# Two of eight experts computed for every token, the other six still by gathered rows

### What is the reference?

```python
top_p, top_i = jax.lax.top_k(probs, TOP_K)            # 2 of 8 experts per token
top_p = top_p / jnp.sum(top_p, -1, keepdims=True)
...
cap = int(np.ceil(N * TOP_K / N_EXP * CAP_F))          # 640
keep = within < cap
...
exp_in = padded_tokens.reshape(N_EXP, cap, H)
act = jax.nn.gelu(jnp.einsum('ech,ehf->ecf', exp_in, moe_w1), approximate=False)   # 128 -> 512
exp_out = jnp.einsum('ecf,efh->ech', act, moe_w2).reshape(N_EXP * cap, H)          # 512 -> 128
weighted = exp_out * padded_probs[:, None]
moe = jnp.zeros((N, H)).at[padded_ids].add(weighted)
return hidden_after_attn + moe.reshape(S, B, H)
```

### What was edited?

Experts 0 and 1 are computed for all 2048 tokens in eight dense blocks (2 experts x 4 blocks of 512 tokens), from the transposed tokens that ScalarE now also writes as fp32r; VectorE makes their low parts. The gate, set to zero where a token is past the expert's 640 places, is applied on VectorE as the result is added to the residual stream on the chip. Experts 2 to 7 keep gather and scatter, 30 indirect DMAs of each kind in a layer instead of 40. `sums` starts from zeros and holds only what those six add; at the end both layers load it back, VectorE adds it to the stream, and the last layer stores that. One list, `expert_order`, fixes the order of the work on PE, ACT and DVE; the first dense blocks stand ahead of the ranking and between its parts. The places of an expert are found and handed to GpSimd in two parts, three blocks and two.

```diff
+DE = 2
...
+        def expert_order():
+
+            yield "all_first", (0,)
+            yield "all_first", (1,)
+            yield "all_second", (0, 0)
+            yield "tables", ()
+            yield "all_second", (0, 1)
+            yield "bases", ()
+            yield "all_first", (2,)
+            yield "place", (DE, 0)
+            yield "all_second", (1, 0)
+            yield "place", (DE, 1)
+            yield "all_second", (1, 1)
+            yield "keep", ()
+            yield "all_evict", (0,)
+            yield "all_evict", (1,)
+            yield "all_first", (3,)
+            for u in range(2):
+                yield "place", (DE + 1 + u, 0)
+                yield "all_second", (2 + u, 0)
+                yield "place", (DE + 1 + u, 1)
+                yield "all_second", (2 + u, 1)
+                yield "all_evict", (2 + u,)
+            yield "turn", (DE,)
+            yield "all_first", (4,)
+            yield "low", (DE,)
+            for e in range(DE, E):
+                d = e + 4 - DE
+                yield "first", (e, 0)
+                yield "first", (e, 1)
+                if e + 2 < E:
+                    yield "split", (e + 2,)
+                yield "second", (e, 0)
+                yield "evict", (e, 0)
+                if e + 3 < E:
+                    yield "place", (e + 3, 0)
+                if e + 1 < E:
+                    yield "turn", (e + 1,)
+                if d < 4 * DE:
+                    yield "all_second", (d, 0)
+                if e + 1 < E:
+                    yield "low", (e + 1,)
+                yield "second", (e, 1)
+                yield "evict", (e, 1)
+                if e + 3 < E:
+                    yield "place", (e + 3, 1)
+                if d < 4 * DE:
+                    yield "all_second", (d, 1)
+                    yield "all_evict", (d,)
+                if d + 1 < 4 * DE:
+                    yield "all_first", (d + 1,)
+
+        first_no, evict_no = {}, {}
+        for step in expert_order():
+            for names, no in ((("first", "all_first"), first_no), (("evict", "all_evict"), evict_no)):
+                if step[0] in names:
+                    no[step[1]] = len(no)
+        FIRSTS, EVICTS, GE = len(first_no), len(evict_no), E - DE
...
+                zeros = mask_row[:, 0:C].unsqueeze(1).broadcast_to((P, NT, C))
+                sp.dma_start(of_tiles(sums_d[0:B * T]), zeros).then_inc(s_m0, 16)
...
+                sp.wait_ge(s_sum, 16 * SB * GE * (m + 1))
+                    sp.dma_start(back[:, TB * c:TB * c + TB], of_tiles(sums_d[T * c:T * c + T])).then_inc(s_back[c], 16)
...
-            if stages[-1] in "DF":
-                sp.wait_ge(s_sum, 16 * SB * E * (gqa_no[stages[-1]] + 1))
             for c in range(B):
                 if stages[-1] in "DF":
-                    src = sums_d[T * c:T * c + T].rearrange("(p t) c -> p (t c)", t=4)
-                    sp.dma_start(out[c].rearrange("(p t) c -> p (t c)", t=4), src).then_inc(s_out, 16)
-                    continue
-                if stages[-1] in "AC":
+                    sp.wait_ge(s_half, 8 * gqa_no[stages[-1]] + 4 + c + 1)
...
                 def gather(e):
-                    k, u = E * m + e, (E * m + e) % 3
-                    pool.wait_ge(s_idx, k + 1)
-                    if k >= 3:
-                        pool.wait_ge(s_ye, 2 * (k - 2))
+                    k = GE * m + e - DE
+                    if e >= DE + 3:
+                        pool.wait_ge(s_ye, EVICTS * m + evict_no[e - 3, 1] + 1)
                     for h, (b0, nb) in enumerate(HALVES):
+                        pool.wait_ge(s_idx, 2 * k + h + 1)
                         for i in range(b0, b0 + nb):
-                            pool.indirect_dma_start(xg[u][:, i], None, rows_d,
-                                                    bass.IndirectOffsetOnAxis(take_at[:, e, i:i + 1], 0)).then_inc(s_xg[u][h], 16)
+                            pool.indirect_dma_start(xg[k % 3][:, i], None, rows_d,
+                                                    bass.IndirectOffsetOnAxis(take_at[:, e, i:i + 1], 0)).then_inc(s_xg[k % 3][h], 16)
...
-                for e in range(3):
+                for e in range(DE, DE + 3):
                     gather(e)
-                for e in range(E):
+                for e in range(DE, E):
                     scatter(e)
                     if e + 3 < E:
                         gather(e + 3)
...
+                def layer1(step, cols, high, low_, x_high, x_low):
+                    for j in range(HB):
+                        n = HB * (FIRSTS * m + first_no[step]) + j
+                        if n >= 3:
+                            pe.wait_ge(s_hid, n - 2)
+                        o, fs = psum[n % 3][:, 0:cols], slice(P * j, P * j + P)
+                        mm(o, high[:, fs], x_high, start=True, stop=False)
+                        mm(o, high[:, fs], x_low, start=False, stop=False)
+                        mm(o, low_[:, fs], x_high, start=False, stop=True).then_inc(s_fps, 1)
+
+                def all_first(d):
+
+                    e, c = divmod(d, B)
+                    pe.wait_ge(s_wlow, E * m + e + 1)
+                    pe.wait_ge(s_xTl, 4 * no + c + 1)
+                    layer1((d,), T, wd_high[e], wd_low[e], xTh[:, c], xTl[:, c])
+
+                def all_second(d, half):
+
+                    bank = 6 if d in (1, 3) else 5
+                    if half == 0:
+                        pe.wait_ge(s_sw2[d // B], 16 * (E // 2 * m + 1))
+                        pe.wait_ge(s_hid, HB * (FIRSTS * m + first_no[d,] + 1))
+                        take(bank, s_ye, EVICTS * m + evict_no[d,] + 1)
+                    for i in (2 * half, 2 * half + 1):
+                        for j in range(HB):
+                            ins = mm(psum[bank][:, P * i:P * i + P], dhid[d % 2][:, j, P * i:P * i + P], w2d[d // B][:, j],
+                                     start=(j == 0), stop=(j == HB - 1))
+                    if half:
+                        ins.then_inc(s_yps, 1)
...
-                    turned(t + 2, 2)
+                    turned(t + 2, 2, split=True)
...
+                    V.tensor_scalar(keep, counts[:, 0:P], float(CAP), None, ALU.is_le).then_inc(s_kept, 1)
+                    dve.wait_ge(s_kturn, m + 1)
+                    tt(dgate, gate[:, :, 0:DE], psum[7][:, 0:P].rearrange("p (t e) -> p t e", e=E)[:, :, 0:DE], ALU.mult).then_inc(s_dgate, 1)
...
+                def all_evict(d):
+                    e, c = divmod(d, B)
+                    bank = 6 if d in (1, 3) else 5
+                    dve.wait_ge(s_yps, EVICTS * m + evict_no[d,] + 1)
+                    for i in range(TB):
+                        k = TB * c + i
+                        ins = V.scalar_tensor_tensor(out=x[:, k], in0=psum[bank][:, P * i:P * i + P], scalar=dgate[:, k, e:e + 1],
+                                                     in1=x[:, k], op0=ALU.mult, op1=ALU.add)
+                        if i < TB - 1:
+                            mark(ins)
+                    settle()
+                    ins.then_inc(s_ye, 1)
+
+                for e in range(DE):
+                    split_first(e)
                 for c in range(B):
                     xs = x[:, TB * c:TB * c + TB]
                     V.scalar_tensor_tensor(out=xs, in0=go[:, TB * c:TB * c + TB], scalar=0.5, in1=xs, op0=ALU.mult, op1=ALU.add).then_inc(s_half, 1)
-                for e in range(E):
-                    if e:
-                        evict(e - 1, 1)
-                    if e + 2 < E:
-                        split_first(e + 2)
-                    if e + 3 < E:
-                        place(e + 3, 0)
-                    evict(e, 0)
-                    if e + 1 < E:
-                        low(e + 1)
-                    if e + 3 < E:
-                        place(e + 3, 1)
-                evict(E - 1, 1)
-                if not last_stage:
-                    for c in range(B):
-                        dve.wait_ge(s_back[c], 16 * (m + 1))
+                    dve.wait_ge(s_xT, 4 * t + c + 1)
+                    tt(xTl[:, c], xT[:, c, 0:T], xTh[:, c].bitcast(F32), ALU.subtract).then_inc(s_xTl, 1)
+                for e in range(DE, DE + 2):
+                    split_first(e)
+                dve.wait_ge(s_half, 8 * m + 4)
+                route(1, no)
+                units = dict(bases=tables, keep=keep_tokens, place=place, all_evict=all_evict, evict=evict, low=low, split=split_first)
+                for name, args in expert_order():
+                    if name in units:
+                        units[name](*args)
+                dve.wait_ge(s_ye, EVICTS * (m + 1))
+                for c in range(B):
+                    dve.wait_ge(s_back[c], 16 * (m + 1))
+                    xs = x[:, TB * c:TB * c + TB]
+                    tt(xs, xs, back[:, TB * c:TB * c + TB], ALU.add).then_inc(s_half, 1)
+                    dve.wait_ge(s_half, 8 * m + 4 + c + 1)
```

(161 more changed lines are left out.)

38 lines of the change are left out of this document (18 added, 20 removed).

### Where does the old version spend its time?

How to read it: one execution, slowest core, us unless ns; L and a number is a source line. 1 busy time by engine, 2 the same in 40 slices (tenths; PEclk the granted TensorE clock), 3 DMA queues, 4 the chain that set the end, 5 groups by cost and what they waited for, 6 DMA issues and landing times.

```text
span 1240.3 us, 15859 instructions
## 1 busy us (share of the span) xinstructions
PE 962.2 (78%) x5135; PEld 763.7 (62%) x5135; DVE 821.6 (66%) x2163; ACT 506.9 (41%) x955; POOL 309.8 (25%) x281
## 2 busy tenths in 40 slices
PE   4999999599999799999946648774595835668772
PEld 4788887366666578888843648774242823558672
DVE  6788887578888578888887755420657887655310
ACT  2777775136666457777711105331100110124330
POOL 1000000524322200000020126887100020146885
PEclk9999999679999979999988758887798967659786
DMA  5222230232323022211200105653200000135643
GB/s 145 104 85 68 85 102 1 65 106 78 103 78 86 1 87 69 85 51 51 69 1 0 34 16 122 77 64 33 72 0 1 1 1 0 34 77 83 71 61 57
DMA packets 67243, 72.01 MB, mean 58 GB/s; under 512 B 10852, under 2 KB 51208, under 8 KB 65064
## 3 DMA queue, kind: packets, MB, share of 16 engines
q1 hardware_dynamic: 53032, 60.22, 15.8%
q0 software_dynamic: 14144, 10.95, 9.1%
HBM read 55.16 MB, written 19.14 MB: 60 GB/s over the span
## 4 chain that ended last, share of the span: by engine, by line
PE 58%; DVE 16%; POOL 12%; issue 7%; ACT 3%; DMA 3%; SPq 1%; POOLq 0%; DVEq 0%; ACTq 0%
POOL sums L624 9%; PE psum_all L713 5%; PE psum_all L715 5%; PE psum_all L714 5%; PE psum_all L700 5%; PE psum_all L701 4%; PE psum_all L702 4%; PE psum_all L867 4%; PE psum_all L975 4%; POOL big L612 4%; PE psum_all L887 3%; PE psum_all L855 3%; DVE small L1224 2%; PE psum_all L673 2%; PE psum_all L684 2%
## 5 line engine op out<-in xcount | busy, mean ns | idle before, releaser
L1110 ACT ACTIVATE big<-psum_all,b1T 128x512 f32<-128x512 f32 x256 | 179.4, 701 | 84.9 <-PE psum_all L702 84.8
L641 POOL TENSOR_TENSOR rstd<-veps,mhalf 128x8 f32<-128x8 f32 x20 | 33.8, 1691 | 627.2 <-DVE veps L1231 627.2
L624 POOL DMA_INDIRECT sums<-big,put_at x80 | 125.6, 1570 | 41.6 <-issue 21.9
L1110 ACT ACTIVATE bigr<-psum_all,b1T 128x512 fp32r<-128x512 f32 x192 | 133.8, 697 | 0.0
L1481 DVE CUSTOM_DVE_ANT_0 masked<-psum_all,mask_row 128x512 bf16<-128x512 f32 (+3 forms) x256 | 113.2, 487 | 24.6 <-PE psum_all L867 24.3
L1414 DVE TENSOR_TENSOR bigr<-big,bigr 128x512 fp32r<-128x512 f32 x192 | 120.8, 684 | 0.0
L1133 ACT ACTIVATE big<-psum_all 128x512 f32<-128x512 f32 (+1 forms) x192 | 89.0, 531 | 67.4 <-PE psum_all L855 66.4
L713 PE MATMUL psum_all<-bigr,w2h 128*128 128x512 f32 x256 | 102.1, 399 | 4.8 <-DVE bigr L1417 4.8
L700 PE MATMUL psum_all<-xTh,w1h 128*128 128x512 f32 x256 | 103.2, 403 | 0.0
L701 PE MATMUL psum_all<-xTl,w1h 128*128 128x512 f32 x256 | 102.1, 399 | 0.0
L702 PE MATMUL psum_all<-xTh,w1l 128*128 128x512 f32 x256 | 102.1, 399 | 0.0
(11 more groups left out here) (238 smaller groups left out, 2065.5 us busy)
## 6 DMA issues: line engine op xcount, KB each, us to landing
big<-gates SPq DMA_DIRECT2D x16, 1024.0 KB, 4.7
w<-in_L_ffn_W_dram SPq DMA_DIRECT2D x32, 256.0 KB, 3.1
w<-in_L_ffn_moe_w_dram SPq DMA_DIRECT2D x32, 256.0 KB, 3.5
bigr<-qaug SPq DMA_DIRECT2D x16, 256.0 KB, 3.1
rows<-xn SPq DMA_DIRECT2D x8, 256.0 KB, 2.4
sums<-x SPq DMA_DIRECT2D x8, 256.0 KB, 3.4
qaug<-xTh SPq DMA_DIRECT2D x6, 256.0 KB, 3.1
kaug<-xTh SPq DMA_DIRECT2D x6, 256.0 KB, 3.0
```

The lines of the kernel that those rows point to most:

```text
L624: pool.indirect_dma_start(sums_d, bass.IndirectOffsetOnAxis(put_at[:, e, i:i + 1], 0), ey[u][:, i], None, compute_op=ALU.add).then_inc(s_s ...
L1110: act_of = lambda dst: A(dst, psum[h][:], ACT.Relu, bias=bias)
```

### How long did it take before?

| what | value |
|---|---|
| time, median of 3 | 1246.05 us (1243.46 to 1249.82) |
| profiled execution | 1242.06 us, span 1240.3 us |
| PE busy | 962.2 us (78%) |
| DVE busy | 821.6 us (66%) |
| ACT busy | 506.9 us (41%) |
| POOL busy | 309.8 us (25%) |
| gathers, L612 POOL DMA_INDIRECT x80 | 79.1 us busy, 989 ns each |
| scatters, L624 POOL DMA_INDIRECT x80 | 125.6 us busy, 1570 ns each |
| second product, L792 PE MATMUL 128x128 x640 records (16 experts) | 87.8 us busy, 300 ns each |
| ranking of the middle layer (L798) starts | 724.51 us |
| ranking of the last layer (L798) starts | 1086.23 us |
| PE's last work ahead of it (L684, router logits) ends | 717.69 us (714.46 + 3.23) |
| chain that ended last, from 1080 us on | POOL sums L624 33.7%; issue 19.5%; POOL big L612 13.9% |

### What did the forecast say?

GpSimd's queue was taken to bound the kernel. About 17 us less in each of two layers gave 1246 - 34 = 1212, plus 2 us for waits: 1214 us, 8 times in 10 between 1195 and 1236.

### What happened to the run time?

Faster: a run takes 3.6% less time than it did.

The changed kernel takes 1201.42 us (1200.21 to 1204.34) against 1245.95 us (1243.46 to 1249.82) before: a ratio of 0.9643, 95% interval 0.9613 to 0.9674. The profiled execution has a span of 1198.5 us, 41.8 us under that of before.

The account below looks back on a forecast made before the run.

Parts of the forecast that it names:

- two experts less in GpSimd's queue: GpSimd, each grouped layer: ten gathers and ten scatters less, two rounds of 15.8 us, 31.5 us in all.
- the limit moves from GpSimd to TensorE: Grouped layers: TensorE's work grows from 78 to 113 us, so TensorE instead of GpSimd bounds them.
- The size of TensorE's work: TensorE, each grouped layer: eight dense blocks at 6.7 us and six gathered experts at 9.8 us, 113 us.
- The record of 0.124 us: TensorE at full clock: 151 records took 18.78 us, 0.124 us each, used to price experts and dense blocks.
- The tail behind TensorE: Last layer's end: last scatters (five at 1.86 us), landing, load back, addition and store, about 20 us by estimate.
- some 7 us of the dense work: TensorE ahead of the ranking: some 7 us of its 113 us fit into a wait where it stood idle.
- a ranking later by 3 us: VectorE ahead of the ranking: low parts and four weight splits delay it by an estimated 3 us.
- TensorE's sum: Last layer: 113 us, some 7 of it in the wait, plus 8 us of gaps; from about 1079 to near 1200.
- the forecast of 155: Last layer, from its last normalisation to the end: forecast to be about 17 us shorter than before.
- 17 were forecast: Middle layer: about 17 us gained, as in the last; its tail grows little since it already loaded sums back.
- the 2 us allowed for more waits: Whole kernel: 2 us added to the sum of 1212 for more waits in the longer in-order lists.
- The forecast's strongest way to the other side: TensorE granted 0.80: 113 us become 141, layer ends at 1248, kernel about 1258 us; slower had chance 0.09 overall.

### Why was the prediction right, and where its sum was off?

1201 us lies inside the forecast range of 1195 to 1236, 13 us under the likeliest time of 1214. The direction and the mechanism held; some terms of the sum were off in size.

The main cause is the one forecast: two experts less in GpSimd's queue, two rounds (five scatters and five gathers) less of about 15.8 us in each of the two grouped layers. In the last layer the stretch from the first scatter to the end of the last one fell from 110.4 to 81.0 us, and the layer, from its last normalisation to the end, from 172.4 to 150.8 us. With one dense expert instead of two, and so seven rounds instead of six, the stretch was 94.4 us and the kernel took 1225.4 us, on a chip where the kernel before took 1243.45 and, by the ratio of 0.9643, the changed kernel is estimated at 1199.1; the three other times below are from there too.

The claim that the limit moves from GpSimd to TensorE held, by a narrow margin. TensorE waited 1.5 us in all between 1064.6 and 1176.8 us, and a round took 16.12 us, where five scatters and five gathers alone need 15.8. With the dense blocks left out the round fell only to 15.8 to 15.9 us and the kernel to 1184.6 us: at two dense experts both queues are nearly full. With the ranking put ahead of the dense blocks TensorE stood idle for 7.6 us in the last layer, and the kernel took 1212.2 us.

The size of TensorE's work was well read: 113 us and 8 of gaps were forecast; from its first dense matmul to its last (1059.88 to 1176.8 us) it was 116.9, of them 1.5 of waiting. The record of 0.124 us, a mean over a window of before, was a little long for a second product: 40 records took 4.47 us (2.68 + 1.79), 0.112 each. The tail behind TensorE was forecast at 20 us, an estimate of which only the five scatters had rows; it was 21.7 us (1176.8 to 1198.5). It was not built as forecast: the path left TensorE with the result of expert 6, at about 1166 us, and ran on through ten scatters, since those of the last expert waited for the landing of the five before them and not for TensorE.

Two steps failed. The first: some 7 us of the dense work were to fit into TensorE's wait ahead of the ranking. At the distances of full clock they would have: 24 matmuls at 0.23 us and 16 records at 0.112 are 7.3 us, by estimate. They took 12.2 us, at a mean granted clock of 0.61, and 0.6 us of it was a wait for ScalarE. The first dense matmul, the first matmul of the ranking, and the window between them, in the changed kernel's last layer:

```profile
1059.88 0.77 PE L829 MATMUL psum_all<-xTh,bigr 128*128 128x512 f32 x1
...
1072.12 0.39 PE L858 MATMUL psum_all<-slot_constants,rt 128*128 128x128 f32 x2
```

```profile
1059.88:1072.12 12.24, 11.67 (x41) 9.08 (x42) 7.36 (x25) 6.16 (x10) 0.00 (x0) 0.61 0.16 29
```

VectorE had the ranking's input done at 1068.0 us, 20.3 behind the last normalisation (18.1 before), and the ranking began at 1072.1, 24.4 us behind it instead of 18.3 (1072.12 - 1047.68 against 1086.23 - 1067.94), since TensorE works in order and dense blocks stood before it.

The second: a ranking later by 3 us was put on the path on top of TensorE's sum. It came 6.1 us later and cost nothing there that a run shows, since TensorE had dense work meanwhile: its waits in the layer hold none for gathered rows. With GpSimd held back until all five blocks of places were there, the middle layer's first gather came 1.9 us later and its first scatter no later. Once the limit had moved to TensorE, a delay of GpSimd's start was no longer a term. These 3 us, and TensorE's sum shorter by 4 us than forecast, less 1.7 us more of tail and 1.1 us of later start, make the 4 to 5 us by which the last layer beat the forecast of 155. The middle layer gained 20.6 us where 17 were forecast, the 2 us allowed for more waits did not show, and the last 2.7 us are between executions: the medians differ by 44.5 us, the two profiled executions by 41.8.

The forecast's strongest way to the other side was that TensorE would be granted only 0.80 of its clock through the layer. (Its 1258 us is not worked out: 8 us more in each of two layers would be about 1262.) In the rounds this did not come true: TensorE hardly ever waits there, and its granted clock is 1.00. In the kernel before, where TensorE waited for rows in each round but the first, it was 1.00 in the second round and 0.78 to 0.89 in the next three. The second and the third, from the trace of before (PE's busy time stands behind the comma, the clock third from the end):

```profile
1137.10:1152.90 15.80, 11.92 (x95) 11.22 (x93) 7.35 (x19) 5.56 (x12) 12.72 (x11) 1.00 0.74 80
1152.90:1168.60 15.70, 11.52 (x77) 11.08 (x78) 5.50 (x15) 5.57 (x12) 12.69 (x10) 0.78 0.69 77
```

So most of the added work ran at 2.4 GHz, where a part of the old had run at 1.2; the first blocks, behind a stretch in which TensorE had paused for up to 6.6 us, ran largely at 1.2, as told above. The Trainium skill, "TensorE: Matmul & The Clock Gate", Part 1, says that the throttled state is the default and that activity releases it. The trace agrees in these stretches: 0.61 on the mean behind the pauses ahead of the ranking, 1.00 in the rounds without a pause.

The early hand-over of three blocks, named in the change, is no part of the gain: with the places handed over whole the kernel took 1198.6 us, against 1199.1.

### What carries over to other kernels?

Work that one engine does per piece in a full in-order queue can be traded for more work on an engine that waits for it: 51 us of TensorE work freed 31.5 us of GpSimd in a layer and cost 9 us of time there (7 by the medians of the runs). Sum both queues for each split and stop where they meet; here one more expert on the dense side would fall on TensorE, which is full (that was not tried). When the limit has moved, leave out of the sum the delays of the engine that was the limit before, as long as nothing on the new path waits for it, and price work that is moved into an idle stretch at the clock that is granted there.

### What did the runs show of the hardware that was not expected?

The granted clock did not rise at the same place in two executions of the same TensorE instructions. The first 24 dense matmuls of the last layer took 10.5 us in the changed kernel (1059.88 to 1070.34) and 8.6 us in the run in which GpSimd waits for all five blocks of places (1058.46 to 1067.05); the start distance went from 0.43 to 0.23 us later in the one than in the other, and the ranking, the first scatter and the end of the layer shifted with it. In the middle layer of the changed kernel the same 24 took 8.5 us (718.72 to 727.24). Differences of 2 us between runs in such a stretch say nothing of the change.

TensorE's first dense block stood 0.6 us for ScalarE, whose Gelus stand behind the router's Exp in its order of work, and the Exp waited 4.27 us for VectorE. The timeline of the changed kernel:

```profile
1062.37 0.31 ACT L1173 ACTIVATE rt<-rt 128x128 f32<-128x128 f32 x1 [4.27 <-DVE rt L1391]
1062.69 1.28 ACT L1181 ACT_TABLE_LOAD   x1
...
1063.99 1.57 ACT L1181 ACTIVATE big<-psum_all 128x512 f32<-128x512 f32 x3
```

The load took 1.28 us, and the first Gelu began 0.02 us behind it. The Trainium skill, "ScalarE: Activation LUTs", section "What ACT_TABLE_LOAD costs", has about 1283 ns for the load, with which this row agrees, and some 1380 ns of drain besides, of which this stretch shows nothing, neither between the Exp and the load (0.01 us) nor behind it.
